# Attention on one Trainium2 core: the value matmuls placed between the two pairs of scores of a unit, the maxima behind the second pair

**Profile.** How to read it: one execution, slowest core, us unless ns; L and a number is a source line. 1 busy time by engine, 2 the same in 40 slices (tenths; PEclk the granted TensorE clock), 3 DMA queues, 4 the chain that set the end, 5 groups by cost and what they waited for, 6 DMA issues and landing times. The chain is left out here.

```text
span 1579.5 us, 21389 instructions
## 1 busy us (share of the span) xinstructions
PE 1423.5 (90%) x6865; PEld 860.2 (54%) x6865; DVE 943.9 (60%) x1498; ACT 672.3 (43%) x1216; POOL 506.5 (32%) x518
## 2 busy tenths in 40 slices
PE   8899969898999999999998753299999999999995
PEld 6344423333343434344443642188888888888884
DVE  2687755455566666666560474266766666666764
ACT  2222213344445555555555130244444545444543
POOL 1122221011111111111111467535554445544544
PEclk9999966799899999999999655599999999999998
DMA  9333255151222231313000640266677776777776
GB/s 300 133 107 107 80 133 108 28 155 32 49 60 50 59 79 29 81 28 81 2 1 1 186 164 1 71 150 166 167 188 194 184 172 166 170 201 179 187 169 153
DMA packets 106172, 180.46 MB, mean 114 GB/s; under 512 B 28450, under 2 KB 55586, under 8 KB 101730
## 3 DMA queue, kind: packets, MB, share of 16 engines
q1 hardware_dynamic: 85218, 136.39, 31.1%
q0 software_dynamic: 20896, 43.34, 13.6%
HBM read 131.32 MB, written 48.09 MB: 114 GB/s over the span
## 5 line engine op out<-in xcount | busy, mean ns | idle before, releaser
L652 DVE TENSOR_REDUCE max_part<-m_bank 128x2 f32<-128x1024 f32 (+2 forms) x320 | 325.8, 1061 | 245.8 <-PE m_bank L728 183.6
L635 ACT ACTIVATE probs<-s_bank 128x512 f32<-128x512 f32 (+3 forms) x640 | 308.0, 533 | 315.5 <-PE s_bank L769 313.4
L785 PE MATMUL o_bank<-probs,v_all 128*33 128x512 f32 (+3 forms) x1280 | 279.4, 560 | 0.0
L769 PE MATMUL s_bank<-q_st,k_st 98*128 98x512 f32 (+3 forms) x640 | 236.1, 443 | 21.1 <-DMA q_st<-neg_rows 14.5
L1390 POOL DMA_INDIRECT out<-y_sb,rows_i x96 | 172.6, 1798 | 193.0 <-DVE y_sb L1503 172.2
L769 PEld LDWEIGHTS s_bank<-q_st,k_st 98*128 98x128 f32 x640 | 109.1, 196 | 174.4 <-issue 92.4
L1573 PE MATMUL gu<-x_p,w_gu_p 128*128 128x320 f32 x1152 | 176.3, 311 | 2.8 <-DVE x_p L1473 2.8
L1573 PEld LDWEIGHTS gu<-x_p,w_gu_p 128*128 128x128 f32 x1152 | 173.6, 190 | 7.5 <-DVE x_p L1473 3.0
L604 POOL TENSOR_SCALAR_AFFINE_SELECT probs<-probs 128x256 f32<-128x256 f32 x128 | 52.0, 406 | 299.6 <-ACT probs L635 298.8
L1368 POOL DMA_INDIRECT x_g<-x_norm,rows_g x102 | 105.7, 1036 | 101.8 <-issue 33.6
L785 PEld LDWEIGHTS o_bank<-probs,v_all 128*33 128x33 f32 x1280 | 63.2, 114 | 126.3 <-issue 114.8
(11 more groups left out here) (178 smaller groups left out, 1861.0 us busy)
## 6 DMA issues: line engine op xcount, KB each, us to landing
w_gu<-in_w_gu SPq DMA_DIRECT2D x35, 768.0 KB, 6.6
q_st<-qk_parts SPq DMA_DIRECT2D x48, 256.0 KB, 7.9
k_st<-qk_parts SPq DMA_DIRECT2D x48, 256.0 KB, 8.8
w_d<-in_w_d SPq DMA_DIRECT2D x35, 256.0 KB, 6.5
w_d<-in_w_d SPq DMA_DIRECT2D x70, 128.0 KB, 7.6
c_gu<-in_w_gu_s SPq DMA_DIRECT2D x17, 512.0 KB, 9.9
qk_parts<-part_hi SPq DMA_DIRECT2D x32, 256.0 KB, 2.5
qk_parts<-part_lo SPq DMA_DIRECT2D x32, 256.0 KB, 2.8
```

Source lines behind the costliest of these rows:

```text
L635: nc.scalar.activation(probs[:, blk % KEEP_P, q0:], s_bank[:, h, q0:], ACT.Exp, scale=DH ** -0.5).then_inc(s_exp, 1)
L652: nc.vector.tensor_reduce(max_part[:, :, i, c], m_bank[:, u % 2, :, 0:w], AX.X, ALU.max).then_inc(s_red, 1)
L769: nc.tensor.matmul(s_bank[:, h, q0:], k_st[s][h][:, (kt + j) * P:(kt + j + 1) * P], q_st[s][h][:, c * CH + q0:(c + 1) * CH], start=True, s ...
L785: last = nc.tensor.matmul(o_bank[64 * h:64 * h + DH + 1, c % 2, q0:], v_all[:, kt + j, 2 * st + h, :], probs[:, (4 * n + 2 * j + h) % KEEP ...
```

**Timings so far.**

| | before |
|---|---|
| median of 3 runs | 1579.06 us (1576.12 to 1584.48) |
| the profiled execution: its own time | 1581.24 us |
| span of its profile | 1579.5 us |
| TensorE matmul busy, whole span | 1423.5 us (90%) |
| VectorE, ScalarE, GpSimd busy | 943.9, 672.3, 506.5 us |
| TensorE matmul busy in 600 to 700 us, within attention | 99.69 of 100 us |
| VectorE, ScalarE busy in the same stretch | 61.73, 54.75 us |
| granted TensorE clock, 280 to 320, 360 to 400, 600 to 700 us | 0.79, 0.88, 1.00 |

**Reference program.**

```python
# h = layernorm(x) * (1 + ca) + sa;  T = 2048 tokens, 16 heads of 32
scores = jnp.einsum('bthd,bshd->bhts', q, k * scale)
scores = scores + causal_mask
attn = jax.nn.softmax(scores, axis=-1)
out = jnp.einsum('bhts,bshd->bthd', attn, v)
...
x = x + ga * attention(h)
x = x + gb * mixture_of_experts(layernorm(x) * (1 + cb) + sb)
```

**Change tried.** Within a unit, TensorE's order was: first pair of scores, first batch of maxima, second pair of scores, further batches of the unit, turn of a finished chunk, value matmuls of the unit before. It becomes: first pair of scores, turn of a finished chunk, value matmuls of the unit before, second pair of scores, all batches of the unit. No instruction is added or removed, and the other engines' programs stay as they are.

```diff
@@ -809,13 +809,7 @@
                             pe.wait_ge(s_ld[s], (st // 2 + 1) * 192)
                         if kt == 0:
                             pe.wait_ge(s_mrow[c], (st + 1) * 64)
-                        batches = STEP_BATCHES[st][n]
                         scores(st, s, n, 0, first)
-                        if batches:
-                            batch(st, *batches[0], first, last)
-                        scores(st, s, n, 1, first)
-                        for ahead, b in batches[1:]:
-                            batch(st, ahead, b, first, last)
                     if turn_at(n, first) is not None:
                         earlier, k = turn_at(n, first)
                         turn(st - earlier, k)
@@ -823,6 +817,10 @@
                         pv(st - 1, 1 - s, N_S - 1, False)
                     if 1 <= n <= N_S:
                         pv(st, s, n - 1, first)
+                    if n < N_S:
+                        scores(st, s, n, 1, first)
+                        for ahead, b in STEP_BATCHES[st][n]:
+                            batch(st, ahead, b, first, last)
```

**Estimate beforehand.** The prediction took TensorE as the limit in attention (99.69 us busy from 600 to 700 us). Its terms, 15 + 9 + 4 + 3 - 6 = 25 us, gave 1604 us, 8 in 10 between 1588 and 1622.

**Effect.** Run time went up by 3.2%.

| | before | after |
|---|---|---|
| median | 1579.49 us (1576.12 to 1584.48, 4 runs) | 1633.37 us (1626.84 to 1635.45, 4 runs) |
| ratio | | 1.0322, 95% interval 1.0296 to 1.0349 |
| span of the profile | 1579.5 us | 1633.7 us |

What follows compares the result with a forecast made beforehand.

Steps and rivals of the forecast that it cites:

- Direction: Whole kernel: the change makes it slower, chance 0.84, against 0.10 for within half a per cent and 0.06 for faster.
- the wait for the bank: Units 2 and 3, stages 2 to 8: value matmuls wait for chunk 3's late normalizing, 2.2 us, 7 times: 15 us.
- a remark beside it: Early in the kernel: more gaps could hold the clock down longer, toward 1620 us; not a term of the sum.
- The select: Diagonal units: values follow exponentials and the 0.41 us select too closely, 0.1 to 0.2 us in 32 units: 4 us.
- Rows of maxima: First two stages: scores wait longer for rows placed by DMA, 2.5 to 3 us in 3 or 4 places: 9 us.
- Double batches of maxima: Double batches now back to back on TensorE wait for reductions: 3 us.
- The small waits that should vanish: TensorE in attention: the few small waits of the old order go away, minus 6 us.
- The way to the other side: Attention: small waits vanish, closer running makes up the normalizing wait, only rows cost a little: about 1577 us; no separate chance.

**Why the prediction was wrong.**

The main cause of the loss: VectorE takes its instructions in program order, and in a unit the reductions of the maxima stand ahead of normalizing. With the maxima moved to the end of TensorE's unit, the reductions come later, and normalizing, whose input was ready all along, comes later still (in stage 4 the input was there at 544.0 us, and normalizing began at 548.2). TensorE then waits for the bank that normalizing frees (14.9 us in 7 waits), GpSimd, held by the same result, delivers a masked tile late (7.4 us in 6 waits), and behind such waits TensorE's clock falls to 1.2 GHz. In the changed kernel, moving only the normalizing ahead of the reductions on VectorE brought the time from 3.2% to 0.7% above the kernel before. (A stage below is one of the eight passes over two heads.)

- **Direction, and the wait for the bank: right.** It was forecast at 2.2 us, 7 times, 15 us; the trace has 14.9 us in 7 waits (2.8 us in stage 2, 1.6 in stage 3, 2.1 in each of stages 4 to 8).
- **The clock: the step that failed.** The sum, 25 us, priced the waits at their own length. It had no term for a fall of the clock behind them; a remark beside it had early gaps hold the clock down toward 1620 us. Measured in attention are 32.7 us more idle time and, on top, 21.6 us more busy time for the same matmuls: 15.1 in stages 1 to 3, where the remark looked, and 6.6 in stages 4 to 8, where the clock had been 1.00 and nothing was forecast. With the idle time alone the kernel would have taken about 1612 us, an estimate from 1579.5 + 32.7. Three idle reductions on VectorE ahead of normalizing, added to the kernel before with TensorE's order untouched, made 14.0 us of waits and cost 29 us. In the changed kernel two stages with equal work and 3.8 us idle each took 76.8 us at clock 1.00 and 78.4 at 0.98. The granted clock was 0.50 from 705.4 to 708.8 us, right behind a wait of 2.10 us, and the value matmuls there took 3.57 us instead of 1.91. The Trainium skill, "TensorE: Matmul & The Clock Gate", section "What's actually happening", gives TensorE two levels, 2.4 GHz and 1.2 GHz, set by how busy it has been. The trace agrees: the clock shares 1.00 and 0.50 are these two levels, and the lower one came behind an idle TensorE.
- **The select (GpSimd's zeroing above the diagonal): the wrong mechanism and half the size.** The forecast was 0.1 to 0.2 us in each of 32 diagonal units, 4 us, from values that follow exponentials and select too closely. (Such units are 8 in a stage, 64 in all.) Measured were 8.3 us in 7 waits. Only the last, 0.9 us at the end of stage 8, is of the forecast kind. The other six, 7.4 us in stages 2 and 4 to 8, come because GpSimd's residual of chunk 0 (gate and add, 0.73 + 0.73 us) waits for the late normalizing and the selects of the next unit stand behind it. It is the same delay passed on through a second queue. In stage 4 the residual starts at 560.67 us and the selects at 562.29, though the exponentials of the first were done at 558.86. The Trainium skill, "PSUM — Partial Sum Buffer", section "Engine vs sequencer instructions", says that the queues of ScalarE, VectorE and GpSimd are strict FIFO. The trace agrees with it by these times.
- **Rows of maxima: half the wait, and a time that came out right by luck.** The forecast was 9 us, 2.5 to 3 us in 3 or 4 places. Two waits grew, by 1.9 us each, and the whole by 4.0 us (14.5 to 18.5). Putting the old order back in four units of the first two stages gave 9 us by itself and 11 us beside the VectorE edit, uncertain by 8 and 5 us: what is more than 4 us is clock or within the noise.
- **Double batches of maxima: right, a little low.** Forecast were 3 us. In the first three stages, where the double batches are, the waits for reduced maxima went from 5.8 to 10.8 us.
- **The small waits that should vanish: mostly not there.** Minus 6 us were forecast. In stages 4 to 7 the kernel before waited only 0.3 us each for reduced maxima; these 1.2 us are gone, and so is one early wait of 1.4 us for a copied row of maxima. The waits for exponentials stayed (6.4 and 7.0 us).
- **The way to the other side: didn't come.** It held that VectorE and TensorE would run closer and make up the normalizing wait, for about 1577 us. Nothing made it up: stages 4 to 7 have 3.8 us of idle time each against 0.3 before.

The sum by what was measured: 32.7 us idle (14.9 bank, 8.3 select, about 4.0 rows and 4.4 reductions and exponentials by the list of waits, less the 1.4 that is gone; the rest smaller gaps) and 21.6 us clock make 54.3 us for attention; the spans differ by 54.2. With both edits (VectorE's order, and the old order in four units) the kernel took 1582.18 us beside 1582.46 before the change, ratio 1.0005 (0.9982 to 1.0029), so nothing of size is left unexplained. What stays open is how much of the clock's share belongs to which wait: with only the bank's wait removed the ratio was 1.0154 (1.0103 to 1.0205), too wide to divide it.

**What to carry to other kernels.**

When work on the limiting engine is moved, go through the program of every engine that serves it and look for a result that now stands behind the moved work in that engine's order though it doesn't need it, and follow it through one more queue. Such a result can be moved ahead on the serving engine: here that alone gave back 39 of 51 us. And where TensorE runs nearly without gaps, price a new wait of some 2 us at more than its length. In this kernel it was about twice, as a mean: 14.0 us of waits cost 29, with 22 to 35 us by the interval, and single waits cost nothing beyond their length.

**What the runs showed of the hardware.**

With TensorE otherwise without gaps, a wait of 2.1 us was followed by a fall of the granted clock from 1.00 to 0.50, but not each time: in one execution of the changed kernel stages 4, 6, 7 and 8 had such a fall, in the last 0.6 us of the wait or right at its end, and stage 5, with the same work, the same idle time and the same wait (2.11 us, then 1.91 us of value matmuls against 3.57 in stage 6), had none. A stretch of 3.4 us at the lower level cost 1.6 us. With the bank's wait removed and waits of 1.25 us left, three of stages 4 to 8 still had a fall, up to 2.3 us behind the wait. The four executions of that kernel took 1599.72 us at a mean granted clock of 0.920, 1605.46 at 0.916, 1611.77 at 0.912 and 1614.33 at 0.909: the same program, and the longer the lower the clock. The Trainium skill, "Trainium Kernel Development and Optimization", section "Performance Expectations", calls the busy time of matmuls a bad metric for how close a kernel is to roofline, because matmuls are pipelined. No run here measures that reason; what the trace shows is that the busy time can rise without more work, from 1423.5 to 1450.6 us with the same 6865 matmuls at a lower clock.
